# Self-attention without loops: parity-masked keys, two output banks in turn, TensorE transposes kept

## The diff under test

The scores are computed from 32 rows (a pair of heads) of the unmasked queries against keys that are kept twice, once with the odd heads' rows zero and once with the even heads' (KM). The masked keys are written by VectorE when the keys are quantised (one operation more for each of the 8 key tiles), and GpSimd's `sa_mask` goes. The tile's output accumulates in MP bank `t % 2`, and its transposition and projection use that same bank. nmx and nms get 4 slots instead of 2. On GpSimd the drain between factor and rounding becomes a semaphore. All loops over tiles are written out; waits are on constants. The order of scores, transposes and values on TensorE stays (transposes 3 steps behind, values 4).

```diff
-        KT1 = kq16[:, DC * B * S:2 * DC * B * S].rearrange("p (k n) -> p k n", k=DC)
+        KM = [x.rearrange("p (k n) -> p k n", k=DC) for x in (kq16[:, DC * B * S:2 * DC * B * S], a2_all[:, SAB * S // 2:].bitcast(BF16))]
...
+        SC = [SP[:, 0:2, :], SP[:, 2:4, :]]
...
-            def sa_mask(t, pair):
-                h, half = 2 * pair, 2 * pair // HH
-                g.tensor_tensor(QM[:, h:h + 2, :], QT1[:, half, bass.ds(t * P, P)].unsqueeze(1).broadcast_to((P, 2, P)),
-                                head_of16[:, h % HH:h % HH + 2].unsqueeze(2).broadcast_to((P, 2, P)), ALU.mult).then_inc(signal("sa_qm"), 1)
...
+            def sa_factor(k):
+                i = k % SAB
+                pool.wait_ge(signal("sa_rec"), k + 1)
+                g.tensor_tensor(rfac[:, i:i + 1], rrec[:, i:i + 1], inv[:, 3:4], ALU.mult).then_inc(signal("sa_fac"), 1)
+            def sa_round(k):
+                i = k % SAB
+                pool.wait_ge(signal("sa_fac"), k + 1)
+                if k >= SAB:
+                    pool.wait_ge(signal("sa_tp"), k - SAB + 1)
-                g.tensor_tensor(rfac[:, i:i + 1], rrec[:, i:i + 1], inv[:, 3:4], ALU.mult)
-                g.drain()
                 g.tensor_scalar(RN[:, i, :], EX[:, i, :], rfac[:, i:i + 1], HROUND, ALU.mult, ALU.add).then_inc(signal("sa_rn"), 1)
...
-            def sa_scores(b, t, h):
-                k = t * H + h
-                if not (isinstance(t, int) and k < 2):
-                    pe.wait_ge(signal("sa_exp"), k - 1)
-                if h % 2 == 0:
-                    pe.wait_ge(signal("sa_qm"), H // 2 * t + h // 2 + 1)
+            def sa_scores(k):
+                t, h = divmod(k, H)
+                half, j, u = h // HH, h % HH // 2, h % 2
+                rows_of = slice(j * 2 * HD, (j + 1) * 2 * HD)
+                if k >= len(SC):
+                    pe.wait_ge(signal("sa_exp"), k - len(SC) + 1)
                 for c in range(2):
-                    mm = pe.matmul(SP[:, 2 * (h % 2) + c, :], QM[:, h, :],
-                                   KT1[:, h // HH, b * S + c * 512:b * S + (c + 1) * 512], start=True, stop=True)
+                    at = t // TB * S + c * 512
+                    mm = pe.matmul(SC[k % len(SC)][:, c, :], QT1[rows_of, half, t * P:(t + 1) * P], KM[u][rows_of, half, at:at + 512],
+                                   start=True, stop=True)
                 mm.then_inc(signal("sa_sp"), 1)
...
-                if h == 0:
-                    pe.wait_ge(signal("sa_on"), t)
+                if h == 0 and t >= 2:
+                    pe.wait_ge(signal("sa_x"), t - 1)
                 for c in range(TB):
-                    mm = pe.matmul(MP[:, 0, h * HD:(h + 1) * HD], PT[:, h % 2, c * P:(c + 1) * P],
-                                   V1[:, b * TB + c, h * HD:(h + 1) * HD], start=c == 0, stop=c == TB - 1)
+                    mm = pe.matmul(MP[:, t % 2, h * HD:(h + 1) * HD], PT[:, k % 2, c * P:(c + 1) * P],
+                                   V1[:, t // TB * TB + c, h * HD:(h + 1) * HD], start=c == 0, stop=c == TB - 1)
...
+                    if i == 1:
+                        v.tensor_scalar(dst, st, 127.0, parity[:, 0:1], ALU.min, ALU.mult)
+                        v.tensor_scalar(odd, st, 127.0, parity[:, 1:2], ALU.min, ALU.mult).then_inc(signal("a_q"), 1)
+                    else:
+                        v.tensor_scalar(dst, st, 127.0, None, ALU.min).then_inc(signal("a_q"), 1)
...
-            sa_tile(0, True)
-            with dve.Fori(1, T) as t:
-                sa_tile(t, False)
...
+            for k in range(T * H + H):
+                if k < T * H:
+                    sa_max(k)
+                if 1 <= k <= T * H:
+                    sa_reciprocal(k - 1)
+                if LAG <= k < T * H + LAG:
+                    sa_evacuate(k - LAG)
+                if k >= H and k % H == LAG + 8:
+                    sa_residual(k // H - 1)
+                if k >= H and k % H == LAG + 9:
+                    statistics(k // H - 1, k % 2, 1)
```

More of the change, by code:

```diff
@@ L52 @@
 SAB = 4
+LAG = 3
 TS = 32
@@ L182, in program @@
         et_all = ET_space[:].rearrange("p g n -> p (g n)")
-        QM = et_all[:, 0:S].bitcast(BF16).rearrange("p (h q) -> p h q", h=H)
         PT = et_all[:, S:2 * S].bitcast(BF16).rearrange("p (i n) -> p i n", i=2)
@@ L189, in program @@
         RN = e_all[:, 0:SAB * S // 2].bitcast(F16).rearrange("p (i n) -> p i n", i=SAB)
-        nmx = sb("nmx", [P, 2])
-        nms = sb("nms", [P, 2])
+        nmx = sb("nmx", [P, SAB])
+        nms = sb("nms", [P, SAB])
         rsum = sb("rsum", [P, SAB])
@@ L443, in _ @@
             powers(8, signal("mv0"), T, 2, mv[0][:, :, 1], 1.0, 1e-5, TB, T)
-            def sa_mask(t, pair):
-                h, half = 2 * pair, 2 * pair // HH
-                g.tensor_tensor(QM[:, h:h + 2, :], QT1[:, half, bass.ds(t * P, P)].unsqueeze(1).broadcast_to((P, 2, P)),
-                                head_of16[:, h % HH:h % HH + 2].unsqueeze(2).broadcast_to((P, 2, P)), ALU.mult).then_inc(signal("sa_qm"), 1)
             def sa_bias(t):
                 g.tensor_tensor(row(X, t), row(X, t), rows["L3_xattn_a1_bo"][:], ALU.add).then_inc(signal("sa_b"), 1)
-            def sa_round(t, h):
-                i = h % SAB
-                k = t * H + h
+            def sa_factor(k):
+                i = k % SAB
                 pool.wait_ge(signal("sa_rec"), k + 1)
-                if not (isinstance(t, int) and k < SAB):
+                g.tensor_tensor(rfac[:, i:i + 1], rrec[:, i:i + 1], inv[:, 3:4], ALU.mult).then_inc(signal("sa_fac"), 1)
[3 more added lines that the diff above has]
+                if k >= SAB:
                     pool.wait_ge(signal("sa_tp"), k - SAB + 1)
-                g.tensor_tensor(rfac[:, i:i + 1], rrec[:, i:i + 1], inv[:, 3:4], ALU.mult)
-                g.drain()
                 g.tensor_scalar(RN[:, i, :], EX[:, i, :], rfac[:, i:i + 1], HROUND, ALU.mult, ALU.add).then_inc(signal("sa_rn"), 1)
[L464 to L471, removed]
-            pool.wait_ge(signal("a_q"), 6 * NCH)
[L474 to L477, removed]
-                sa_tile(t, False)
-            sa_tile(T - 1, True)
+            pool.wait_ge(signal("a_q"), 6 * NCH)
+            for k in range(T * H):
+                sa_factor(k)
+                sa_round(k)
+                if k % H == 4:
+                    sa_bias(k // H)
             powers(9, signal("mv1"), T, 3, mv[1][:, :, 1], 1.0, 1e-5)
@@ L776, in sa_scores, with sa_transposes @@
                 for c in range(2):
-                    mm = pe.matmul(SP[:, 2 * (h % 2) + c, :], QM[:, h, :],
-                                   KT1[:, h // HH, b * S + c * 512:b * S + (c + 1) * 512], start=True, stop=True)
+                    at = t // TB * S + c * 512
+                    mm = pe.matmul(SC[k % len(SC)][:, c, :], QT1[rows_of, half, t * P:(t + 1) * P], KM[u][rows_of, half, at:at + 512],
+                                   start=True, stop=True)
                 mm.then_inc(signal("sa_sp"), 1)
-            def sa_transposes(t, h):
-                k = t * H + h
+            def sa_transposes(k):
@@ L783, in sa_transposes, with sa_values @@
                 pe.wait_ge(signal("sa_rn"), k + 1)
-                if not (isinstance(t, int) and k < 2):
+                if k >= 2:
                     pe.wait_ge(signal("sa_pt"), k - 1)
                 for c in range(TB):
-                    mm = pe.transpose(TP16[h % 2][:, c * P:(c + 1) * P], RN[:, h % SAB, c * P:(c + 1) * P], ident16[:])
+                    mm = pe.transpose(TP16[k % 2][:, c * P:(c + 1) * P], RN[:, k % SAB, c * P:(c + 1) * P], ident16[:])
                 mm.then_inc(signal("sa_tp"), 1)
-            def sa_values(b, t, h):
-                pe.wait_ge(signal("sa_pt"), t * H + h + 1)
-                if h == 0:
-                    pe.wait_ge(signal("sa_on"), t)
+            def sa_values(k):
+                t, h = divmod(k, H)
+                pe.wait_ge(signal("sa_pt"), k + 1)
+                if h == 0 and t >= 2:
+                    pe.wait_ge(signal("sa_x"), t - 1)
@@ L801, in sa_out_transposes @@
                 pe.wait_ge(signal("sa_on"), t + 1)
-                if not (isinstance(t, int) and t == 0):
-                    pe.wait_ge(signal("sa_x"), t)
                 for k in range(DC):
-                    mm = pe.transpose(MP[:, 1, k * P:(k + 1) * P], on[:, k * P:(k + 1) * P], ident[:])
+                    mm = pe.transpose(MP[:, t % 2, k * P:(k + 1) * P], on[:, k * P:(k + 1) * P], ident[:])
                 mm.then_inc(signal("sa_otp"), 1)
@@ L810, in sa_out_projection @@
                 for k in range(DC):
-                    mm = pe.matmul(MP[:, 1, 0:D], OT[:, k, :], W["L3_xattn_a1_wo"][:, k, :], start=k == 0, stop=k == DC - 1)
+                    mm = pe.matmul(MP[:, t % 2, 0:D], OT[:, k, :], W["L3_xattn_a1_wo"][:, k, :], start=k == 0, stop=k == DC - 1)
                 mm.then_inc(signal("sa_yp"), 1)
[L814 to L842, removed]
```

(97 more changed lines are left out.)

## The computation

```python
def _fq(x, delta, zp, n_bits):
    xi = _round_ste(x / delta) + zp
    xq = jnp.clip(xi, 0.0, 2.0 ** n_bits - 1.0)
    return (xq - zp) * delta
...
h1 = _ln(x, ln1_g, ln1_b)
q, k, v = h1 @ a1_wq, h1 @ a1_wk, h1 @ a1_wv            # split into 16 heads
sim = jnp.einsum('bhid,bhjd->bhij', _fq(q, dq, 128.0, 8), _fq(k, dk, 128.0, 8)) * SCALE
attn = jax.nn.softmax(sim, axis=-1)
out = jnp.einsum('bhij,bhjd->bhid', _fq(attn, dw, 0.0, 8), _fq(v, dv, 128.0, 8))
x = out @ a1_wo + a1_bo + x
```

## The kernel as it stood

| what | value |
| --- | --- |
| median of 3 runs | 1329.39 us (1328.32 to 1331.77) |
| profiled execution: time, span | 1332.59 us, 1330.9 us |
| busy share: PE, DVE, ACT, POOL | 80%, 70%, 57%, 51% |
| busy in 540 to 1020 us (480 us): PE, DVE, ACT, POOL | 347.01, 462.58, 391.23, 394.52 us |
| granted clock of TensorE in 540 to 1020 us | 0.95 |
| POOL L447, the masked query | x128, 78.3 us, mean 614 ns |
| POOL L462, the rounded probabilities | x256, 287.3 us, mean 1122 ns; idle before it 43.4 us, of it 43.2 "issue" |
| POOL L460, the factor | 0.19 us each |
| PE L777, one score matmul, 128*128 by 512 | 376 / 379 / 634 ns (min, median, max) |
| PE L787, one transpose, 128*128 | 217 / 219 / 314 ns (min, median, max) |
| ACT L1053, nms; ACT L1057, exponential | mean 294 ns; mean 1204 ns, then 0.19 us to read the row sum |
| once in a tile on DVE: L1356, L1225, L1230, L1232 | 0.41, 0.43, 0.18, 0.40 us |

### Its profile

One profiled execution on the slowest core, in us unless ns is written; L12 is line 12 of the kernel. 1 busy time (PEld: TensorE's weight loads), 2 busy tenths in 40 slices (PEclk: granted clock), 3 DMA queues, 4 the chain that ended last, 5 costly groups with the idle time before them and its releaser, 6 DMA issues.

```text
span 1330.9 us, 27612 instructions
## 1 busy us (share of the span) xinstructions
PE 1061.3 (80%) x10055; PEld 734.1 (55%) x10055; DVE 930.4 (70%) x1430; ACT 757.4 (57%) x1432; POOL 675.3 (51%) x892
## 2 busy tenths in 40 slices
PE   4889858898999986776777676777775666799998
PEld 3677646677666653444555454554544444465565
DVE  2887847887222247999999999999996599622211
ACT  3666636666312246888887888888885465412110
POOL 3444545674000005888888888888885675300000
PEclk8899979999999998999898999999898597699999
DMA  5600001100000100000000000000000000000000
GB/s 159 176 19 6 6 19 49 65 1 2 1 1 0 64 0 1 2 0 0 0 0 0 0 1 1 0 0 0 0 0 0 1 1 1 1 0 16 16 16 16
DMA packets 28611, 21.42 MB, mean 16 GB/s; under 512 B 12731, under 2 KB 27005, under 8 KB 28285
## 3 DMA queue, kind: packets, MB, share of 16 engines
q1 hardware_dynamic: 28541, 20.43, 5.3%
HBM read 15.68 MB, written 4.19 MB: 15 GB/s over the span
## 4 chain that ended last, share of the span: by engine, by line
PE 45%; DVE 25%; issue 15%; ACT 7%; POOL 4%; POOLq 2%; SPq 2%; DVEq 1%; DMA 0%; ACTq 0%
DVE nmx L1339 10%; PE MP L707 8%; PE SP L858 8%; PE SP L777 5%; PE SP L728 4%; PE MP L652 4%; PE MP L596 3%; DVE sm L1204 3%; DVE mx L1188 3%; PE TP L632 2%; DVE ET L1351 2%; POOLq L461 2%; PE MP L666 2%; PE SP L613 2%; PE SP L756 2%
## 5 line engine op out<-in xcount | busy, mean ns | idle before, releaser
L1339 DVE TENSOR_REDUCE nmx<-SP 128x1 f32<-128x1024 f32 x256 | 311.8, 1218 | 14.0 <-PE SP L777 13.3
L1057 ACT ACTIVATE hT<-SP,nms,sim_scale 128x1024 f32<-128x1024 f32 x256 | 308.3, 1204 | 12.1
L462 POOL TENSOR_SCALAR E<-hT,rfac 128x1024 f16<-128x1024 f32 x256 | 287.3, 1122 | 43.4 <-issue 43.2
L777 PE MATMUL SP<-kq,ET 128*128 128x512 bf16 x512 | 166.6, 410 | 97.5 <-ACT hT L1057 93.3
L787 PEld LDWEIGHTS TP<-ident,E 128*128 128x128 f16 x2048 | 138.8, 103 | 100.6 <-POOL E L462 63.0
L787 PE MATMUL TP<-ident,E 128*128 128x128 f16 x2048 | 168.7, 229 | 17.7 <-POOL E L462 17.1
L1351 DVE TENSOR_SCALAR ET<-TP 128x1024 bf16<-128x1024 f16 x256 | 173.7, 679 | 1.7 <-PE TP L787 1.4
L1188 DVE TENSOR_REDUCE mx<-SP 128x16 f32<-128x1232 f32 x64 | 91.7, 1432 | 78.1 <-PE SP L613 49.1
L1053 ACT ACTIVATE nms<-nmx,sim_scale 128x1 f32<-128x1 f32 x256 | 75.4, 294 | 84.2 <-DVE nmx L1339 83.3
L795 PE MATMUL MP<-V,ET 128*128 128x16 bf16 x2048 | 90.8, 171 | 32.2 <-DVE ET L1351 16.3
L378 POOL TENSOR_TENSOR E<-E,rec 128x1232 f32<-128x1232 f32 x32 | 72.0, 2250 | 85.5 <-DVE rec L1209 68.3
(11 more groups left out here) (197 smaller groups left out, 1938.1 us busy)
## 6 DMA issues: line engine op xcount, KB each, us to landing
X<-in_x SPq DMA_DIRECT2D x4, 512.0 KB, 8.0
big<-in_L_xattn_W SPq DMA_DIRECT2D x2, 1024.0 KB, 11.1
scratch<-AT SPq DMA_DIRECT2D x4, 512.0 KB, 3.1
A<-scratch SPq DMA_DIRECT2D x2, 1024.0 KB, 5.3
big<-in_L_xattn_ff_w SPq DMA_DIRECT2D x1, 2048.0 KB, 8.7
out<-X SPq DMA_DIRECT2D x4, 512.0 KB, 2.9
w_L_xattn_ff_w<-in_L_xattn_ff_w SPq DMA_DIRECT2D x1, 1024.0 KB, 9.0
A<-in_L_xattn_Wk SPq DMA_DIRECT2D x3, 256.0 KB, 6.0
```

What stands on the lines that cost most here:

```text
L462: g.tensor_scalar(RN[:, i, :], EX[:, i, :], rfac[:, i:i + 1], HROUND, ALU.mult, ALU.add).then_inc(signal("sa_rn"), 1)
L777: mm = pe.matmul(SP[:, 2 * (h % 2) + c, :], QM[:, h, :], KT1[:, h // HH, b * S + c * 512:b * S + (c + 1) * 512], start=True, stop=True)
L1057: s.activation(EX[:, h % SAB, :], SP[:, 2 * (h % 2):2 * (h % 2) + 2, :].rearrange("p a n -> p (a n)"), ACT.Exp, bias=nms[:, h % 2:h % 2 + ...
L1339: v.tensor_reduce(nmx[:, h % 2:h % 2 + 1], SP[:, 2 * (h % 2):2 * (h % 2) + 2, :].rearrange("p a n -> p (a n)"), AX, ALU.max, negate=True). ...
```

## Forecast, written ahead of the run

VectorE was taken to bound the self-attention; of its 26 or 27 us of waits for scores 8 stay and 18 are won, with under 1 us won at the start and up to 1 us added: 1312 us, range 1302 to 1325.

## On the chip

The edit cost 5.8% of the run time.

The changed kernel takes 1407.24 us (median of 4 runs, 1404.85 to 1407.58) against 1329.55 us: ratio 1.0579, 95% interval 1.0565 to 1.0592. It is 77.7 us slower; the forecast was 1312 us.

What follows compares the result with a forecast made beforehand.

Steps and rivals of the forecast that it cites:

- VectorE bounds the self-attention: Self-attention, 540 to 1020 us: VectorE is busy 462.58 of 480 us and needs 1.80 us for an undisturbed step.
- The way to slower: Self-attention: 32-row matmuls keep TensorE's lower clock, bank loop grows 0.4 us per two steps, kernel about 1350 us; slower 0.08.
- The size of the rest: Self-attention: VectorE's waits for scores are 26 or 27 us, of which 8 stay and 18 are won.
- The reason given first: Self-attention: TensorE stands at transposes for GpSimd, 62.0 us; GpSimd's masked step takes 2.09 us, without the mask 1.48.
- Given second: Tile starts in self-attention: TensorE stands until the output bank is read out, 15.7 us in 15 times; the change removes it.
- The late step that the forecast showed as its example: Self-attention, 708.54 to 710.96 us: a step with late scores costs VectorE 2.42 us, against 1.80 undisturbed.
- Writing out the loops removes nothing that the rows show as a wait on VectorE: Loops over tiles: writing them out was given no win in the sum.
- The operations added for the masked keys: Key quantisation: 8 added VectorE operations of 0.43 us lie where TensorE sets the pace and cost up to 1 us.

## Looking back

### Why the prediction was wrong

**The main cause.** Score matmuls over 32 of the array's 128 rows put TensorE at its lower clock for nearly the whole self-attention. With this edit alone in the kernel before, the clock of 540 to 1020 us fell from 0.95 to 0.50 and the time rose from 1330.0 to 1419.1 us; with the 32 rows made 128 again in the changed kernel (in what follows: the 128-row kernel), the clock rose from 0.51 to 0.94 and the time fell from 1407.2 to 1308.8 us. A step is one head of one tile of 128 queries: two score matmuls, eight transposes and eight value matmuls on TensorE, a maximum, a reciprocal and a copy on VectorE. At 1.2 GHz TensorE needs 2.13 us for it, in which VectorE needs 1.80, so TensorE sets the pace in 255 steps, and takes 2.5 us more at each tile's end.

The clock isn't all of the 2.13 us. Where the kernel before stands at the lower clock, with 128-row scores, TensorE's work of a step takes 1.94 us (0.83, 0.85 and 0.26 from start to start, near 736 us). The other 0.19 come with the 32-row scores: the transposes start 0.14 later behind them, and they start 0.08 later behind the value matmuls, which follow the transposes 0.03 sooner. At the full clock a step's work takes 1.27 us with 32-row scores and 1.09 with 128-row ones, both well under 1.80. So the low clock is what brings TensorE above VectorE's pace, and once there the changes between narrow and full matmuls are, by these steps, over half of the 0.33 us lost in each (an estimate; no run has the one without the other).

**"VectorE bounds the self-attention" failed.** It held for the kernel before, and it still holds with the scores over 128 rows again (VectorE busy 444.67 of the 450 us from 540 to 990 us, clock 0.97). It was carried over to the change on the silent assumption that the clock stays what it was. TensorE was busy in 347 of 480 us, which leaves room at that clock; at half the clock that room is gone, since the work of one step goes from about 1.1 us to 2.13.

**The way to slower was named, and mis-sized in time and in chance.** The forecast named 32-row matmuls at the lower clock as its strongest way to slower, and gave it 1350 us and 0.08. The term priced only the two score matmuls within the loop through one pair of banks, 0.4 us for two steps. (By these numbers a step takes 2.03 us, 0.2 more than forecast, and the sum is 1363 us, not 1350.) But the clock slows all that TensorE does: the transposes went from 0.45 to 0.82 us from start to start, scores from 0.44 to 0.97. The right sum was that of all TensorE work of a step at the lower clock, in line on one engine. In the kernel before a few such steps stand: near 736 us, the clock being 0.83 in 730 to 740 us, a step's transposes and the scores after them had 1.06 and 1.01 us durations and VectorE waited for scores. There was a hint on the chance too: the last cross-attention of the kernel before scores with bf16 matmuls over 32 rows, and its clock was 0.84 in 1060 to 1100 us and 0.71 in 1100 to 1140. That is no proof, since that stage also differs in its work, but it asked for more than 0.08.

The Trainium skill, "TensorE: Matmul & The Clock Gate", section "What's actually happening", says that the clock follows how busy the engine has been of late. Here it doesn't: TensorE was busy for 473.65 of 480 us at a clock of 0.51, and for 347.01 at 0.95. Busy as the profile counts it is not what the clock goes by; the rows in use are at least a part. With scores over 64 rows in the changed kernel, one run, the clock was 0.60 and the time 1389.94 us.

**The size of the rest was about right, in part by luck.** 18 us were forecast for the change at the old clock, down to 1312 us; with 128 rows it measured 21.3, 1308.75 us. All of the 18 were to be waits of VectorE for scores, 26 of which the forecast had got by subtraction. The trace of the kernel before has 13.3 us of such waits (30 times), and the 128-row kernel still has 4.2. What the sum had too much there was made up in part by work on VectorE that it didn't know to go, the copy below.

The reason given first was that GpSimd's masked queries make TensorE stand at the transposes and the scores come late. With the masks put back in the 128-row kernel it took 1309.5 us, 0.8 more and within the spread: there they cost nothing. The forecast set a single masked step of GpSimd, 2.09 us, against VectorE's 1.80; but every second step has no mask, and the pair, 3.57 by the same numbers, is below VectorE's 3.60. In the kernel before it took 3.70 from start to start, drain included, so there GpSimd was a little slower than VectorE. Yet the trace shows no late scores from it. Apart from three in the first steps, 14 of the waits for scores come behind the first values of a new tile, and the other 13 all end with a pair of score matmuls of 1.03 us or more, at the lower clock that TensorE had for a while. So most of the 62.0 us that TensorE stood at the transposes were off the path.

Given second was the stand of TensorE at a tile's first values, whose output bank isn't read out yet, and it is the largest part that was found: with the old banks put back the kernel took 1318.93 us, 10.2 more. The late step that the forecast showed as its example, the maximum at 710.96 us, was such a one. Timeline of TensorE, kernel before:

```profile
710.13 0.34 PE L795 MATMUL MP<-V,ET 128*128 128x16 bf16 x8 [1.39 <-ACT on L1065]
710.33 0.59 PE L777 MATMUL SP<-kq,ET 128*128 128x512 bf16 x2
```

**"Writing out the loops removes nothing that the rows show as a wait on VectorE" failed in its use.** The words hold, since the copy is work and not a wait; but the sum took them to mean that written-out loops win nothing. In a loop the statistics go through a small tile and a copy (0.40 us, with 0.17 idle before it, in each tile); with constant addresses they don't. With the copy put back in the 128-row kernel it took 1314.72 us, 6.0 more. The row of the copy was in the table of before, and the function that drops it is left as it was, so it stood in no line of the diff.

**The operations added for the masked keys cost nothing that shows:** the first maximum starts at 509.3 us, against 510.0 before. The first masked query, which went at the same place, is in that difference too.

### What to carry to other kernels

Fewer rows in a matmul save no time in it and can cost the clock of everything else on TensorE: where a stage's matmuls are narrowed in the contraction, work out TensorE's whole step at 1.2 GHz, with the changes between narrow and full matmuls, and if that is above the pace of the stage, keep the full rows. Here that alone was the difference between 1309 and 1407 us. A wait is worth removing only where it is followed by a wait of the engine that sets the pace; and for loops written out, look for helpers that take another way for constant indices.

### What the runs showed of the hardware

- A score matmul over 32 rows lasts as long as one over 128 at the same clock: 371 against 376 ns at the least, 629 against 634 at the most. The Trainium skill, "TensorE: Matmul & The Clock Gate", section "Why this matters for your kernels", says the same of a single narrow matmul, and the trace agrees; the clock of those around it is not told there.
- In the changed kernel the clock rose now and then behind an output projection (f32 matmuls over 128 rows), as behind those at 604, 751, 860 and 1007 us but not behind those at 641 and 678, and was down again within some 4 us. Timeline of TensorE, changed kernel:

```profile
604.49 2.08 PE L797 MATMUL MP<-w_L_xattn_a_wo,OT 128*128 128x256 f32 x4
...
607.55 0.60 PE L765 MATMUL SP<-kq 32*128 32x512 bf16 x2
608.08 0.62 PE L774 MATMUL TP<-ident,E 128*128 128x128 f16 x8
608.54 0.35 PE L783 MATMUL MP<-V,ET 128*128 128x16 bf16 x8
608.82 0.60 PE L765 MATMUL SP<-A,kq 32*128 32x512 bf16 x2
...
611.32 1.03 PE L765 MATMUL SP<-kq 32*128 32x512 bf16 x2 [0.64 <-ACT hT L1024]
```

For a moment a step takes TensorE 1.27 us (607.55 to 608.82) with the same instructions; two steps on the scores are at 1.03 again. Between the two TensorE had idled 0.36 and 0.64 us. What makes the clock fall there isn't shown: in the 128-row kernel TensorE idles 0.55 us before the scores of a step (724.16 us) and the clock stays up.

- Going from 32-row to 128-row work and back costs a little at either clock. From the scores' start to the transposes' it is 0.53 us against 0.44 at the full clock (128-row kernel, 724.16 to 724.61 us), and 0.97 against 0.83 at the lower one; from the value matmuls' start to the next scores' it is 0.28 against 0.20 (681.02 to 681.22 us in the 128-row kernel) and 0.34 against 0.26. Timeline of TensorE, kernel before, at the lower clock:

```profile
735.64 1.03 PE L777 MATMUL SP<-kq,ET 128*128 128x512 bf16 x2 [0.67 <-ACT hT L1057]
736.47 1.06 PE L787 MATMUL TP<-ident,E 128*128 128x128 f16 x8
737.32 0.41 PE L795 MATMUL MP<-V,ET 128*128 128x16 bf16 x8
737.58 1.01 PE L777 MATMUL SP<-kq,ET 128*128 128x512 bf16 x2
```

The Trainium skill, "TensorEngine Tiling (Array Packing)", section "Key Properties", says that a change of tiling mode drains the engine. The delays in the trace fit that; how much of them is the drain was not measured apart.
